# A graph attention kernel whose edge list is packed on the chip and gathered in slices of 15 tiles

## The diff under test

The packed list leaves out the input list's own loops. In the setup stage VectorE finds them (an entry whose next one has another `dst`), packs source and destination into one word, and moves the rest left by 1, 2, 4, 8 and 16 places in sub-lists of 425 entries. Each sub-list keeps 404 places; the free ones point to a blank table row. The packed list (202,000 places) is written to memory and is worked off in NC = 108 slices of T = 15 tiles. The own term gets the factor 2. In exchange, x is only centred ahead of the first product, on ScalarE, and the root factor is applied when ScalarE copies the product out.

```diff
-T = 16
+T = 15
+SLOTS = 16
-HEAD = 32
+HEAD = 40
+SUB = 4
+ROOM = 404
+SHIFT_BITS = 5
-STARTS_AT = 12
+STARTS_AT = 19
+LIST_AT = 16
...
-    NC = -(-E // (CAP - HEAD))
-    CE = -(-E // NC)
+    M = ER * SUB * ROOM
+    BLANK = N + P
+    NC = -(-M // (CAP - HEAD))
+    CE = -(-M // NC)
...
+                def store_lists():
+                    sp.wait_ge(s_list, 1)
+                    sp.dma_start(dpad[bass.ds(OV + 1, M)].rearrange("(p k) -> p k", p=ER), new_dst).then_inc(s_pad, 16)
+                    sp.dma_start(spad[bass.ds(OV, M)].rearrange("(p k) -> p k", p=ER), new_src).then_inc(s_pad, 16)
+
+                def load_starts():
+                    sp.wait_ge(s_pad, 16 * 12)
+                    sp.dma_start(firsts[:, 0, :], bass.AP(dpad.tensor, dpad.offset + (OV + 1), [[M, 1], [CE, NC]])).then_inc(s_firsts, 16)
+                    sp.dma_start(firsts[:, 1, 1:NC], bass.AP(dpad.tensor, dpad.offset + CE, [[M, 1], [CE, NC - 1]])).then_inc(s_firsts, 16)
+                extra = {1: pad_lists, 3: zero_tails, LIST_AT: store_lists, LIST_AT + 1: load_starts}
...
+            def centre(c):
+                g, j = c // TB, c % TB
+                if j == 0:
+                    act.wait_ge(x_mean, g + 1)
+                nc.scalar.activation(tab_xn[g % 2][:, j, :], tab_x[g % 4][:, j, :], ACT.Identity, bias=tab_centre[g % 2][:, j:j + 1]).then_inc(x_norm, 1)
...
-                nc.scalar.copy(hout[g % 2][:, j, :], hb[k][0:NBLK, 0:HWX]).then_inc(h_copied, 1)
+                nc.scalar.activation(hout[g % 2][:, j, :], hb[k][0:NBLK, 0:HWX], ACT.Copy, scale=rs[:, 3 * (g % 2), j:j + 1]).then_inc(h_copied, 1)
...
+            def list_step(i):
...
+                if i == 0:
+                    dve.wait_ge(s_dst, 48)
+                    link(vec.tensor_tensor(pack_b, this, nxt, ALU.is_equal))
+                elif i == 1:
+                    link(vec.tensor_reduce(kept[:], by_sub(pack_b), AX.X, ALU.add))
...
+                elif i < 10 + 3 * SHIFT_BITS:
+                    k, part = (i - 10) // 3, (i - 10) % 3
+                    old, new, by = words[k % 2], words[1 - k % 2], 1 << k
+                    if part == 0:
+                        link(vec.tensor_scalar(bit, old, k, 1, ALU.logical_shift_right, ALU.bitwise_and))
+                    elif part == 1:
+                        link(vec.scalar_tensor_tensor(new, bit, 0.0, old, ALU.is_equal, ALU.mult))
+                    else:
+                        link(vec.copy_predicated(by_sub(new, 0, LP - by), by_sub(bit, by, LP - by), by_sub(old, by, LP - by)))
...
+                        vec.tensor_tensor_scan(new_dst, at, at, -1.0, ALU.max, ALU.max).then_inc(s_list, 1)
+            LIST_STEPS = 10 + 3 * SHIFT_BITS + 5
...
-                for j in range(TB):
-                    m = vec.tensor_scalar(tab_xn[q][:, j, :], tab_x[g % 4][:, j, :], tab_mv[q][:, j, 0:1], rs[:, 0, j:j + 1], ALU.subtract, ALU.mult)
-                m.then_inc(x_norm, 1)
...
+                while g >= 1 and listed < min(LIST_STEPS, 2 * g + 1):
+                    list_step(listed)
+                    listed += 1
...
-                        c = ch.do(vec.tensor_tensor(den, acc[:, D:HW], es, ALU.add))
+                        c = ch.do(vec.scalar_tensor_tensor(den, es, 2.0, acc[:, D:HW], ALU.mult, ALU.add))
...
-                        c1 = ch.do(vec.tensor_tensor(num[:], hs[:], acc[:, 0:D], ALU.add))
+                        c1 = ch.do(vec.scalar_tensor_tensor(num[:], hs[:], 2.0, acc[:, 0:D], ALU.mult, ALU.add))
...
-                            onehots(p, 14, 16)
+                            onehots(p, 14, T)
...
-                        for i in range(T // 2):
-                            t0, t1 = i * 2, i * 2 + 2
+                        for i in range(NPAIR):
+                            t0, t1 = i * 2, min(T, i * 2 + 2)
```

More of the change, by code:

```diff
@@ L109, in build @@
     EC = E // ER
-    NC = -(-E // (CAP - HEAD))
-    CE = -(-E // NC)
+    LP = EC // SUB
+    M = ER * SUB * ROOM
+    BLANK = N + P
+    SPAN = 1 << SHIFT_BITS
+    NPAIR = (T + 1) // 2
+    NC = -(-M // (CAP - HEAD))
+    CE = -(-M // NC)
     OV = CAP - CE
-    NP = N + P
+    NP = N + P + 1
     CHUNK = GRP * NBLK
@@ L121, in build @@
     NTURN = (TG + TURN - 1) // TURN
-    assert KT == 2 and NB * NBLK == N and NG * GRP == NB and NT * TB == NB and EC * ER == E and E >= CAP and NC * CE - E + 1 <= P and OV + 1 <= P
+    assert KT == 2 and NB * NBLK == N and NG * GRP == NB and NT * TB == NB and EC * ER == E and LP * SUB == EC and M >= CAP and NC * CE - M + 1 <= P and OV + 1 <= P and SUB * ROOM <= EC
     def dram(name, shape, dt=F32):
@@ L171, in build @@
         hid_hi, hid_lo = (sb(n, [P, TOP_K * FT, CHUNK], F32R) for n in ("hid_hi", "hid_lo"))
-        G = [sb(f"G{r}", [P, T, GW]) for r in range(3)]
+        G_all = [sb(f"G{r}", [P, SLOTS, GW]) for r in range(3)]
+        G = [a[:, 0:T, :] for a in G_all]
         def over_g(r, lo, parts, n):
[L176 to L179, removed]
+            return G_all[r][:].rearrange("p t n -> p (t n)")[0:parts, lo:lo + n]
+        dst_i = over_g(2, 0, ER, EC + 1).bitcast(I32)
+        src_i = over_g(2, EC + 1, ER, EC).bitcast(I32)
+        wT = over_g(2, 2 * EC + 1, P, KT * D).rearrange("p (t n) -> p t n", t=KT)
         sentinel = sb("sentinel", [1, 2, P])
         zero_i = sb("zero_i", [1, P], I32)
-        firsts_i = sb("firsts_i", [1, 2, NC], I32)
         firsts = sb("firsts", [1, 2, NC])
@@ L187, in build @@
         fits_i = sb("fits_i", [1, 1], I32)
-        next_f = over_g(2, 0, ER, EC)
-        falls = next_f
+        blank_row = sb("blank_row", [1, HWX])
+        sub_base, kept, in_room = (sb(n, [ER, SUB]) for n in ("sub_base", "kept", "in_room"))
+        totals = sb("totals", [ER, 4])
         XW = TB * D
@@ L192, in build @@
         tab_xn = [over_g(1, lo * XW, NBLK, XW).rearrange("p (j d) -> p j d", j=TB) for lo in (1, 2)]
-        n_falls = sb("n_falls", [ER, 1])
-        xg = [sb(f"xg{q}", [NBLK, GRP, D]) for q in range(2)]
+        n_wrong = sb("n_wrong", [ER, 1])
+        xg_all = sb("xg", [NBLK, 2, GRP, D])
+        xg = [xg_all[:, q] for q in range(2)]
         xng_all = sb("xng", [NBLK, 2, GRP, D])
         xng = [xng_all[:, q] for q in range(2)]
+        pack_a, pack_b = (a[:].rearrange("p q j d -> p (q j d)")[:, 0:EC] for a in (xng_all, xg_all))
+        new_src, new_dst = dst_i[:, 0:SUB * ROOM], pack_a[:, 0:SUB * ROOM]
         stats_p = sb("stats", [P, TB, 6])
@@ L205, in build @@
         tab_mv = [mv_p[0:NBLK], sb("tab_mv", [NBLK, TB, 2])[:]]
+        tab_centre = [sb(f"tab_centre{q}", [NBLK, TB]) for q in range(2)]
         stats, mv, rs, rs_i = stats_p[0:NBLK], mv_p[0:NBLK], rs_p[0:NBLK], rs_ip[0:NBLK]
@@ L216, in build @@
         xres = [sb(f"xres{q}", [P, D]) for q in range(2)]
-        onehot_r = [sb(f"onehot{q}", [P, T, P], F32R) for q in range(2)]
-        onehot = [a[:].bitcast(F32) for a in onehot_r]
+        onehot_all = [sb(f"onehot{q}", [P, SLOTS, P], F32R) for q in range(2)]
+        onehot_r = [a[:, 0:T, :] for a in onehot_all]
+        onehot = [a.bitcast(F32) for a in onehot_r]
         onehot_b = [sb(f"onehot_b{q}", [P, T, P], BF16) for q in range(2)]
@@ L256, in build @@
         g_rows = G[0][0:ER, 0:TG, :]
-        g_src, g_dst, g_dloc = src_w[0][0:ER, 0:TG], dst_w[0][0:ER, 0:TG], dloc[0:ER, 0:TG]
+        g_src, g_dst, g_dloc = src_w[0][0:ER, 0:TG], dst_w[0][:].bitcast(I32)[0:ER, 0:TG], dloc[0:ER, 0:TG]
         g_onehot = onehot[0][0:ER, 0:TG, 0:NBLK]
         g_onehot_r = onehot_r[0][0:ER, 0:TG, 0:NBLK]
-        g_onehotT_r = onehot_r[1][:].rearrange("p t n -> p (t n)")[0:NBLK, 0:TG * ER].rearrange("p (t n) -> p t n", n=ER)
+        g_onehotT_r = onehot_all[1][:].rearrange("p t n -> p (t n)")[0:NBLK, 0:TG * ER].rearrange("p (t n) -> p t n", n=ER)
         g_onehotT = g_onehotT_r.bitcast(F32)
-        g_other = G[2][:].rearrange("p t n -> p (t n)")[0:ER, 0:TG * NBLK].rearrange("p (t n) -> p t n", n=NBLK)
-        g_best = G[1][:].rearrange("p t n -> p (t n)")[0:ER, 0:HEADS * NBLK].rearrange("p (h n) -> p h n", n=NBLK)
+        g_other = G_all[2][:].rearrange("p t n -> p (t n)")[0:ER, 0:TG * NBLK].rearrange("p (t n) -> p t n", n=NBLK)
+        g_best = G_all[1][:].rearrange("p t n -> p (t n)")[0:ER, 0:HEADS * NBLK].rearrange("p (h n) -> p h n", n=NBLK)
         g_alpha, g_logit_t = alpha[0:ER, 0:TG, :], logit[0:ER, 0:TG, :]
@@ L282, in over @@
                 size *= n
-            flat = G[r][:].rearrange("p t n -> p (t n)")[0:parts, lo:lo + size]
+            flat = G_all[r][:].rearrange("p t n -> p (t n)")[0:parts, lo:lo + size]
             names = " ".join("abc"[:len(shape)])
@@ L306, in build @@
         dve_s, act_s = sem("dve_chain"), sem("act_chain")
-        dve_agg_s, dve_general_s, dve_ffn_s, s_next = (sem(n) for n in (
-            "dve_agg_chain", "dve_general_chain", "dve_ffn_chain", "s_next"))
+        dve_agg_s, dve_general_s, dve_ffn_s, s_list = (sem(n) for n in (
```

(128 more changed lines are left out.)

27 lines of the change are left out of this document (7 added, 20 removed).

## The program it belongs to

```python
src = concatenate([_s, _d, loop]); dst = concatenate([_d, _s, loop])
o = argsort(dst, stable=True); src, dst = src[o], dst[o]       # 212,500 entries

def gat_conv(x, src, dst, W, att_src, att_dst, bias, n):        # 4 heads of 64
    h = (x @ W).reshape(n, H, C)
    a_src, a_dst = (h * att_src).sum(-1), (h * att_dst).sum(-1)
    alpha = leaky_relu(a_src[src] + a_dst[dst])
    e = exp(alpha - segment_max(alpha, dst)[dst])
    w = e / segment_sum(e, dst)[dst]
    return segment_sum(w[:, :, None] * h[src], dst).reshape(n, H * C) + bias

x_n = layernorm(x)                                              # 12,500 x 256
src, dst = concatenate([src, loops]), concatenate([dst, loops])
x = x + gat_conv(relu(gat_conv(x_n, src, dst, layer 1)), src, dst, layer 2)
x = x + ffn(layernorm(x))                                       # two experts of eight for all tokens
```

## Baseline

| what | us |
| --- | --- |
| median of three runs | 5082.34 |
| profiled execution, its own time | 5091.45 |
| its span | 5089.6 |
| GpSimd busy (3392 gathers, 953 ns each) | 3235.7 |
| VectorE busy | 3988.1 |
| TensorE matmul busy | 3837.2 |
| ScalarE busy | 1593.4 |
| idle time of GpSimd before the gathers | 1226.3, of it 1176.9 "issue" |

### Its profile

The page is one execution under the profiler, slowest core; times in us unless marked ns, Lnnn a source line. Parts: engine busy times, 40 slices in busy tenths (PEclk is TensorE's granted clock), DMA queues, the critical chain, the costliest instruction groups (busy, mean ns, idle before and its releaser), DMA issues.

```text
span 5089.6 us, 105002 instructions
## 1 busy us (share of the span) xinstructions
PE 3837.2 (75%) x27129; PEld 3030.6 (60%) x27129; DVE 3988.1 (78%) x19373; ACT 1593.4 (31%) x3182; POOL 3235.7 (64%) x3403
## 2 busy tenths in 40 slices
PE   7677777777777777775777777777777777779999
PEld 6455555555555555554555555555555555569998
DVE  8577777777777777776888888888888888867777
ACT  4332333333333333332222322322222222234443
POOL 0577777777777777775777777777777777700000
PEclk9788888888888788886777777777777777789999
DMA  6444444444444444443555555555555555533333
GB/s 208 123 125 122 122 124 122 122 124 122 122 124 122 122 124 123 122 122 96 141 145 140 139 144 140 140 142 143 139 143 142 140 141 144 140 89 95 97 88 78
DMA packets 403747, 648.59 MB, mean 127 GB/s; under 512 B 133826, under 2 KB 288946, under 8 KB 403377
## 3 DMA queue, kind: packets, MB, share of 16 engines
q0 software_dynamic: 162816, 458.71, 34.3%
q1 hardware_dynamic: 240597, 186.89, 12.9%
HBM read 562.02 MB, written 84.24 MB: 127 GB/s over the span
## 4 chain that ended last, share of the span: by engine, by line
POOL 44%; issue 24%; PE 16%; DVE 11%; DMA 3%; ACT 1%; SPq 0%; DVEq 0%; POOLq 0%; ACTq 0%
POOL G L612 44%; PE p_acc L860 3%; PE p_st L856 3%; PE p_acc L772 2%; DMA G<-table,src_w 2%; PE p_xt L860 1%; PE p_h L860 1%; PE p_rows L856 1%; PE p_expand L856 1%; DVE G L1426 1%; ACT hs L971 1%; DVE x L1294 1%; DVE rs L1208 1%; DVE onehot_b L1224 1%; PE p_st L699 1%
## 5 line engine op out<-in xcount | busy, mean ns | idle before, releaser
L612 POOL DMA_INDIRECT G<-table,src_w x3392 | 3234.1, 953 | 1226.3 <-issue 1176.9
L772 PE MATMUL p_acc<-G,onehot 128*128 128x265 f32 x6784 | 2192.4, 485 | 117.9 <-DVE G L1426 105.1
L772 PEld LDWEIGHTS p_acc<-G,onehot 128*128 128x128 f32 x6784 | 1602.1, 245 | 495.2 <-DVE G L1426 109.8
L1426 DVE TENSOR_TENSOR G<-G,p_h 128x512 f32<-128x512 f32 x1696 | 1086.3, 677 | 16.4 <-DVE x L1294 10.5
L1224 DVE TENSOR_SCALAR onehot_b<-node_iota_b,dloc 128x128 bf16<-128x128 bf16 x3392 | 739.7, 259 | 0.1
L699 PE MATMUL p_st<-ident_b,onehot_b 128*128 128x128 bf16 x3392 | 306.2, 242 | 514.0 <-DVE onehot_b L1224 514.0
L954 ACT COPY hT<-p_xt 128x256 f32<-128x256 f32 x212 | 79.0, 372 | 1884.7 <-PE p_xt L723 1884.7
L699 PEld LDWEIGHTS p_st<-ident_b,onehot_b 128*128 128x128 bf16 x3392 | 223.7, 108 | 621.9 <-issue 319.1
L930 ACT COPY onehotT<-p_st 128x1024 bf16<-128x1024 bf16 x424 | 426.9, 1007 | 369.2 <-PE p_st L699 366.7
L710 PE MATMUL p_expand<-parts_q,onehotT 128*128 128x8 bf16 x10176 | 337.9, 168 | 206.0 <-ACT onehotT L930 206.0
L710 PEld LDWEIGHTS p_expand<-parts_q,onehotT 128*128 128x128 bf16 x10176 | 311.9, 103 | 234.8 <-ACT onehotT L930 224.5
(11 more groups left out here) (255 smaller groups left out, 6164.0 us busy)
## 6 DMA issues: line engine op xcount, KB each, us to landing
G<-table,src_w POOLq DMA_INDIRECT x3392
hself<-table SPq DMA_DIRECT2D x212, 132.0 KB, 2.7
table<-hout SPq DMA_DIRECT2D x106, 132.0 KB, 2.8
x_d<-x SPq DMA_DIRECT2D x106, 128.0 KB, 2.5
xn_d<-xn SPq DMA_DIRECT2D x106, 128.0 KB, 2.8
xT_d<-hT SPq DMA_DIRECT2D x106, 128.0 KB, 3.5
xres<-in_x SPq DMA_DIRECT2D x105, 128.0 KB, 2.6
G<-xT_d SPq DMA_DIRECT2D x25, 500.0 KB, 6.4
```

The lines of the kernel that those rows point to most:

```text
L612: pool.indirect_dma_start(out=G[r][:, t, 0:HWX], out_offset=None, in_=tables[l], in_offset=bass.IndirectOffsetOnAxis(ap=src_w[q][:, t:t + ...
L772: m = pe.matmul(p_acc[q][:, 0:GW], onehot[q][:, t, :], G[r][:, t, :], start=(t == 0), stop=(t == T - 1))
L1426: vec.tensor_tensor(hv, hv, p_weight[:, t0:t1, :].unsqueeze(3).to_broadcast([P, 2, HEADS, C]), ALU.mult).then_inc(s["prod_ok"], 1)
```

## Expected

GpSimd's indirect gathers were taken to set the pace in both layers, VectorE close to a tie in the second. 5082 - 95 (layer one) - 89 (layer two) + 22 (setup) = 4920; predicted 4922 us, 8 in 10 between 4885 and 4960.

## Timing with the edit

New time over old: 0.982, so faster.

The kernel takes 4989.73 us (median of four runs, 4985.23 to 4993.79) where it took 5082.52 us in the same rounds: a ratio of 0.982, 95% interval 0.9808 to 0.9832. That is faster by 1.8%, 93 us, where 160 us were forecast; the time lies above the range of 4885 to 4960 us. The profiled execution took 4993.79 us, its span is 4991.9 us.

What follows compares the result with a forecast made beforehand.

Steps and rivals of the forecast that it cites:

- 76 gathers fewer at 1.255 us, 95 us: First layer: 1696 gathers become 1620 at the old pitch, and the layer can follow, VectorE being busy 1485 of 2050 us.
- VectorE's slack in layer two: Second layer: VectorE's 73.8 us idle before first copies, in 100 slices, is not chain, leaving about 19.4 us a slice.
- 0.1 us for waits: Second layer: allowance per slice for gathers (18.9 us) and VectorE (18.7 us) waiting on one another, giving 19.0 us.
- the tile that VectorE saves: Second layer, per slice: saves half a two-tile product (0.34 us), one one-hot (0.22 us) and an estimated 0.15 us smaller work.
- The two more slices a layer: Second layer: 108 slices of 19.0 us against 106 of 20.2 us, 2052 against 2141, 89 us less.
- The second step that failed: the setup: Before the first gather: 159.7 us of setup, paced by VectorE, grows by 22 us.
- 55 us of list passes: Setup: VectorE gains some thirty passes over 1700 elements, most of 1.93 us, together about 55 us, plus small steps.
- 38.5 us of other work: Setup: VectorE loses 100 normalising steps (33.5 us) and about 5 us of list work.
- the late load: Setup: the slice starts are loaded late; included in the 22 us added, with no size of its own stated.
- VectorE's chain in layer two as a risk: Gathers or VectorE's second-layer chain keep the old slice time; with longer setup, 5185 us; slower had chance 0.04.

## Review

### Why the kernel got faster by 93 us and not by 160

**The main cause of the gain.** A layer issues 108 x 15 = 1620 gathers in the place of 106 x 16 = 1696, each at the old pitch of 1.25 us. In layer one, where nothing else is near GpSimd's pace (VectorE was busy 1485 of 2050 us there, TensorE 1517), the gathers went from 2127.5 to 2030.7 us, 96.8 us less. That step of the forecast (76 gathers fewer at 1.255 us, 95 us) was right in its mechanism and its size.

**The step that failed: VectorE's slack in layer two.** The forecast took VectorE's chain for a slice before the change as 20.2 us less all of its idle time ahead of the slice's first copy (73.8 us in 100 slices), 19.4 us. It took 0.7 us off for the missing tile and had 18.7 us, a hair under fifteen gathers (18.9 us); with 0.1 us for waits it came to 19.0 us a slice and 89 us less for the layer. Measured are 19.47 us a slice and 39 us less. Of those 73.8 us the profile put only 27.4 down to a wait for gathers. The other 46.0 stood as "issue": 16 gaps of about 3 us, one in each turn of VectorE's loop of six slices. They are no slack but part of the chain, and a smaller slice doesn't shrink them; after the change they are 50.8 us in 95 slices, 0.53 us a slice, and the wait for gathers is nothing. That is the larger part of the 0.74 us by which VectorE's chain came out above the 18.73 us of the forecast.

That VectorE's chain sets the pace of layer two now, and not the gathers, two runs show. With its loop turned every 12 slices instead of six the layer took 2081.3 us in the place of 2120.4. With one VectorE add of 0.4 us a slice left out (the second bias) it took 2075.6 us. Neither edit touches a gather, a product of TensorE or a buffer. The chain is not all VectorE's own work: 0.63 us a slice in it are a wait for ScalarE, and what a faster ScalarE would give was not tried. GpSimd's new wait for the buffers that the sums hold (65.3 us in the 1850 us looked at) fell to 23.3 and 28.1 us with them; so it comes from VectorE's pace, though the profile puts it down to TensorE.

**A term that was mis-sized: the tile that VectorE saves.** Expected were 0.71 us a slice. VectorE's chain without the loop's gaps went from 19.4 to 19.47 - 0.53 = 18.9 us, so 0.5 us. The odd tile's product takes 411 ns and not half of the pair's 677 ns, and a slice's one-hots cost 327.2 us in 95 slices, 3.4 us, against 3.5 us for sixteen before, as each took 270 ns in the place of 261: 15 of them save 0.1 us and not 0.22. The two more slices a layer, 2 x 19.47 = 39 us, the forecast had counted.

**The second step that failed: the setup.** The forecast had VectorE pace it, before and after, and added 55 us of list passes less 38.5 us of other work, 16.5 us, and some 5 us for the late load of the slice starts, 22 us in all. Measured were 40.3 (first gather at 200.1 us, before at 159.8). Two things in it were wrong. The old setup was not paced by VectorE: 41.5% of its chain lay on TensorE and about 20% on VectorE. And the late load, with what has to follow it, is the mis-sized term. VectorE's passes cost 52.4 us, and the list was ready at 152.0 us, only 6.9 us after the last normalising step of the kernel before (145.1 us). From there the first gather was 48 us away, where it had been 14.7; these 33 us are the rest of the 40.3.

Of the 48 us, 9.3 pass until SyncE begins the list's stores, 16.3 until they have landed, 3.5 with the load of the starts, 3.5 with VectorE's work on them, 9.2 with TensorE, which turns them and multiplies the last blocks, and 6.2 until the first edges are there. Two runs bear this out. With 12 of the passes left out the first gather came 17.1 us earlier, so the passes do pace the changed setup. With each store, 125 rows at once, cut into 112 + 13 rows the stores took 8.7 us, the DMA share rose from 0.32 to 0.97, TensorE's wait for the starts fell from 12.7 to 5.1 us and the first gather came 7.7 us earlier. What an earlier start of the stores would give was not tried.

The Trainium skill, "DMA: Bandwidth & Descriptors", under "Why a DMA increments its semaphore by 16 and not by 1", says that a transfer uses the largest number of engines up to 16 that divides the slowest dimension of both sides; for 125 rows that is 5 of 16, and the 0.32 of this trace agrees with 5/16 = 0.31.

**The sum.** The miss is 4989.7 - 4922 = 68 us, and the stages of the profiled executions give 50 us in layer two and 18 us in the setup. The forecast had the direction right, and named VectorE's chain in layer two as a risk.

### What to carry to other kernels

Before idle time of an engine is booked as slack, read what ended it: only waits for the engine that is to become faster are slack; idle time called "issue" that comes back every fixed number of steps may be a cost of the loop, which here belonged to the chain. When two engines run within a few per cent of each other, making the one faster pays only as far as the other's chain, and more steps multiply the fixed cost of a step on the engine that now sets the pace. A preparation that gains off the critical path must also be followed through its stores and loads up to the first work that waits for it, and a store of 125 rows in one piece is worth splitting where somebody waits for it (here 7.7 us).

### What the runs showed of the hardware that was not expected

Going back to the start of a long loop body cost VectorE 2.9 us a turn before the change (43.2 us in 15 turns), 3.2 us after it (50.8 in 16) and 3.4 us with twelve slices in the body (23.6 in 7). So between these two lengths the turn's price hardly depends on the body, and a body twice as long about halves it per slice. The Trainium skill, "Advanced Engine Details and Errata", gives under "Control Flow Timing" about 51 ns for a branch and 108 ns for a compare and branch; a turn in these traces costs some thirty times the larger of the two (3.2 us), and the measurement decides: more than a branch lies in a turn.

The traces show something that goes with it. The DMA queue that the profile calls "instruction" moves one packet of 8 KB in every one of these gaps, here in one of them after the change, from 3045.8 to 3049 us:

```profile
q14 instruction: 1, 0.01, 0.7%
```

It does so in all 16 gaps before the change, in all 16 after it and in all 7 with twelve slices in the body. The packet starts 0.8 to 1.7 us into the gap, and VectorE's next instruction starts 1.4 to 1.6 us after the packet's end each time, while the queue as a whole moved 307 packets in 4992 us, one in 16 us. This points to a load of instructions at each turn; no run changes it alone, so it is not shown to be the cause.
